# First layer's experts: bias product with 128 rows, and the eighth expert scaled by ScalarE and added by GpSimd

### What is the reference?

```python
expert_out = jnp.einsum('td,edh->teh', x, expert_w) + expert_b[None, :, :]
out = jnp.einsum('te,teh->th', combine_w, expert_out)
...
x = x + gb * _L0_ffn_ref(h, L0_ffn_gate_w, L0_ffn_gate_b, L0_ffn_expert_w, L0_ffn_expert_b)
```

### What was edited?

The bias product's operands `cwT` and `eb` get 128 rows; GpSimd sets both to zero first, and the eight real rows are written over that (the load of `eb` waits for the zeroing). VectorE skips the eighth expert, so a pair has 14 of its operations (`OWN`). ScalarE multiplies the eighth expert's PSUM columns by the token's weight into a new tile `part`, and GpSimd adds `part` to `acc` ahead of its two operations. The wait of a unit for its banks follows: the second half's banks are freed by ScalarE. The last hunks let two loads of the attention stage share one semaphore.

```diff
@@ -750,7 +750,7 @@
         W = sb("W0", [P, NE0 * P])
         gw = sb("gw0", [P, NX0])
         gb = sb("gb0", [P, NX0])
-        eb = sb("eb0", [NE0, P])
+        eb = sb("eb0", [P, P])
         rank = sb("rank0", [P, NX0])
         ranki = sb("ranki0", [P, NX0], mybir.dt.int32)
         probs = sb("probs0", [P, NT, NX0])
@@ -758,14 +758,16 @@
         top = sb("top0", [P, NT])
         den = sb("den0", [P, NT])
         cw = sb("cw0", [P, NT, NE0])
-        cwT = sb("cwT0", [NE0, NT * P])
+        cwT = sb("cwT0", [P, NT * P])
         acc = sb("acc0", [P, 2, 2, P])
+        part = sb("part0", [P, 2, 2, P])
         w_in, v_chain, ranks = sem("w_inx"), sem("v_chainx"), sem("ranks0")
         logits_ready, exp_asked, exp_done = sem("logits_ready0"), sem("exp_asked0"), sem("exp_done0")
         cw_ready, cwT_ps, cwT_ready = sem("cw_ready0"), sem("cwT_ps0"), sem("cwT_ready0")
         y_ready, y_used, seeded, x_added = sem("y_readyx"), sem("y_usedx"), sem("seeded0"), sem("x_added0")
-        bias_ps, scaled = sem("bias_ps"), sem("scaled0")
+        bias_ps, scaled, part_ready = sem("bias_ps"), sem("scaled0"), sem("part_ready")
         EH = NE0 // 2
+        OWN = 2 * NE0 - 2
         UNITS = 3
         ROUTER_SPINS = 5
 
@@ -782,22 +784,30 @@
         @block.sync
         def _(sp):
             for dst, src in ((gw[:, :], d["gw0"]), (gb[:, :], d["gb0"].to_broadcast([P, NX0])),
-                             (W[:, :], d["ew0"]), (eb[:, :], d["eb0"])):
+                             (W[:, :], d["ew0"])):
                 sp.dma_start(dst, src).then_inc(w_in, 16)
+            sp.wait_ge(ranks, 3)
+            sp.dma_start(eb[0:NE0, :], d["eb0"]).then_inc(w_in, 16)
 
         @block.gpsimd
         def _(pool):
             nc.gpsimd.iota(ranki[:, :], pattern=[[-1, NX0]], base=NX0, channel_multiplier=0).then_inc(ranks, 1)
             pool.wait_ge(ranks, 1)
             nc.gpsimd.tensor_copy(rank[:, :], ranki[:, :]).then_inc(ranks, 1)
+            nc.gpsimd.memset(eb[:, :], 0.0).then_inc(ranks, 1)
+            nc.gpsimd.memset(cwT[:, :], 0.0).then_inc(ranks, 1)
 
             for k2 in range(0, NT, 2):
                 par = (k2 // 2) % 2
-                pool.wait_ge(y_used, (k2 + 2) * NE0)
+                pool.wait_ge(y_used, (k2 // 2 + 1) * OWN)
+                pool.wait_ge(part_ready, k2 + 2)
+                nc.gpsimd.tensor_tensor(acc[:, par, :, :], acc[:, par, :, :], part[:, par, :, :], ALU.add)\
+                  .then_inc(scaled, 1)
+                pool.wait_ge(scaled, k2 + 1)
                 nc.gpsimd.tensor_tensor(acc[:, par, :, :], acc[:, par, :, :],
                                         mod[:, 0, 5 * P:6 * P].unsqueeze(1).to_broadcast([P, 2, P]), ALU.mult)\
                   .then_inc(scaled, 1)
-                pool.wait_ge(scaled, k2 // 2 + 1)
+                pool.wait_ge(scaled, k2 + 2)
                 nc.gpsimd.tensor_tensor(x[:, k2:k2 + 2, :], x[:, k2:k2 + 2, :], acc[:, par, :, :], ALU.add)\
                   .then_inc(x_added, 1)
             pool.wait_ge(x_added, NT // 2)
@@ -806,22 +816,36 @@
         def _(act):
             norm.columns_part(act, 0)
             norm.scalar_part(act, 1)
+            act.wait_ge(ranks, 4)
             for i in range(2):
                 ts = norm.part(i)
                 act.wait_ge(exp_asked, i + 1)
                 nc.scalar.activation(probs[:, ts, :], probs[:, ts, :], ACT.Exp).then_inc(exp_done, 1)
             for j in range(EARLY):
                 act.wait_ge(cwT_ps, j + 1)
-                nc.scalar.copy(cwT[:, j * BLK:(j + 1) * BLK], pm[2 + j % 2][0:NE0, :]).then_inc(cwT_ready, 1)
+                nc.scalar.copy(cwT[0:NE0, j * BLK:(j + 1) * BLK], pm[2 + j % 2][0:NE0, :]).then_inc(cwT_ready, 1)
+
+            def last_expert(k2):
+
+                unit = k2 + 1
+                act.wait_ge(y_used, (k2 // 2 + 1) * OWN)
+                for a in range(2):
+                    nc.scalar.activation(part[:, (k2 // 2) % 2, a, :],
+                                         pm[unit % UNITS * 2 + a][:, (EH - 1) * P:EH * P], ACT.Copy,
+                                         scale=cw[:, k2 + a, NE0 - 1:NE0]).then_inc(part_ready, 1)
+
             for k2 in range(0, NT, 2):
                 if k2 in late:
                     act.wait_ge(cwT_ps, EARLY + late.index(k2) + 1)
-                    nc.scalar.copy(cwT[:, late_cols(k2)], pm[7][0:NE0, 0:2 * P]).then_inc(cwT_ready, 1)
+                    nc.scalar.copy(cwT[0:NE0, late_cols(k2)], pm[7][0:NE0, 0:2 * P]).then_inc(cwT_ready, 1)
                 act.wait_ge(bias_ps, k2 // 2 + 1)
                 if k2 >= 4:
                     act.wait_ge(x_added, k2 // 2 - 1)
                 for a in range(2):
                     nc.scalar.copy(acc[:, (k2 // 2) % 2, a, :], pm[6][:, a * P:(a + 1) * P]).then_inc(seeded, 1)
+                if k2:
+                    last_expert(k2 - 2)
+            last_expert(NT - 2)
 
         @block.vector
         def _(dve):
@@ -864,9 +888,9 @@
                 for half in range(2):
                     unit = k2 + half
                     dve.wait_ge(y_ready, unit + 1)
-                    for e in range(EH):
+                    for e in range(EH - half):
                         for a in range(2):
-                            before = unit * NE0 + 2 * e + a
+                            before = k2 // 2 * OWN + half * NE0 + 2 * e + a
                             if half or e:
                                 dve.wait_ge(y_used, before - 1)
                             v.scalar_tensor_tensor(acc[:, (k2 // 2) % 2, a, :],
@@ -919,7 +943,11 @@
                 for half in range(2):
                     unit = k2 + half
                     if unit >= UNITS:
-                        pe.wait_ge(y_used, (unit - UNITS + 1) * NE0)
+                        freed = unit - UNITS
+                        if freed % 2:
+                            pe.wait_ge(part_ready, freed + 1)
+                        else:
+                            pe.wait_ge(y_used, freed // 2 * OWN + NE0)
                     for a in range(2):
                         last = mm(pm[unit % UNITS * 2 + a][:, :], hT[:, (k2 + a) * P:(k2 + a + 1) * P],
                                   W[:, half * EH * P:(half + 1) * EH * P], start=True, stop=True)
@@ -1183,7 +1211,7 @@
         placed_dve, placed_act = sem("placed_dve"), sem("placed_act")
         ones_ready, v_head, mix_clear, mixed, taken, inverted = (
             sem("ones_ready"), sem("v_head"), sem("mix_clear"), sem("mixed"), sem("taken"), sem("inverted"))
-        bo_in, gbo_ready, x_biased, wo_in = sem("bo_in"), sem("gbo_ready"), sem("x_biased"), sem("wo_in1")
+        gbo_ready, x_biased, wo_in = sem("gbo_ready"), sem("x_biased"), sem("wo_in1")
         head_out = [sem("head_out0"), sem("head_out1")]
         block = ctx.enter_context(nc.Block())
         OUT = 2 * GRP
@@ -1206,7 +1234,7 @@
 
         @block.sync
         def _(sp):
-            sp.dma_start(bo[:, :], d["bo"].to_broadcast([P, P])).then_inc(bo_in, 16)
+            sp.dma_start(bo[:, :], d["bo"].to_broadcast([P, P])).then_inc(wo_in, 16)
             sp.dma_start(wo[:, :], d["woT"]).then_inc(wo_in, 16)
             heads.load_queries(sp, 1)
             heads.load_keys(sp, 1)
@@ -1226,7 +1254,7 @@
                     store_sums(sp, h)
             for p in range(2):
                 sp.wait_ge(head_out[p], 16 * OUT * HEADS // 2)
-            sp.wait_ge(wo_in, 16)
+            sp.wait_ge(wo_in, 32)
 
         @block.gpsimd
         def _(pool):
@@ -1242,7 +1270,7 @@
             head(0, 0, False)
             heads.spread_queries(pool, 1)
             head(1, 1, False)
-            pool.wait_ge(bo_in, 16)
+            pool.wait_ge(wo_in, 32)
             nc.gpsimd.tensor_tensor(gbo[:, :], bo[:, :], mod[:, 1, 2 * P:3 * P], ALU.mult).then_inc(gbo_ready, 1)
             pool.wait_ge(gbo_ready, 1)
             for j in range(NBLK):
```

### Where does the old version spend its time?

One profiled execution on the slowest core, in us unless ns is written; L12 is line 12 of the kernel. 1 busy time (PEld: TensorE's weight loads), 2 busy tenths in 40 slices (PEclk: granted clock), 3 DMA queues, 4 the chain that ended last, 5 costly groups with the idle time before them and its releaser, 6 DMA issues. The chain is left out here.

```text
span 1716.5 us, 41766 instructions
## 1 busy us (share of the span) xinstructions
PE 1439.5 (84%) x15026; PEld 980.3 (57%) x15026; DVE 1324.3 (77%) x3652; ACT 952.4 (55%) x2207; POOL 588.5 (34%) x578
## 2 busy tenths in 40 slices
PE   4277877776799579999999999999999985889991
PEld 2266766676764235555555555555555545568870
DVE  6899999999879946666676766666676668749886
ACT  7655555555421326666666666666666654337660
POOL 0876765674103324212222211112222003373445
PEclk7688888888879789999999999999999996879995
DMA  2400000000000011211111111111111000128862
GB/s 75 141 2 1 1 1 1 1 1 1 13 1 1 19 19 29 33 31 31 32 30 31 30 25 26 28 31 32 31 31 31 5 14 9 49 82 247 248 165 90
DMA packets 150357, 71.53 MB, mean 42 GB/s; under 512 B 95234, under 2 KB 135700, under 8 KB 150164
## 3 DMA queue, kind: packets, MB, share of 16 engines
q1 hardware_dynamic: 143316, 60.42, 15.9%
q0 software_dynamic: 4096, 8.40, 1.7%
q10 hardware_dynamic: 2752, 0.26, 0.1%
HBM read 38.11 MB, written 18.35 MB: 33 GB/s over the span
## 5 line engine op out<-in xcount | busy, mean ns | idle before, releaser
L1402 DVE TENSOR_REDUCE ntop<-score 128x1 f32<-128x512 f32 x512 | 317.9, 683 | 252.3 <-PE score L1281 252.3
L1359 ACT ACTIVATE prob<-score,ntop 128x512 f32<-128x512 f32 x512 | 317.5, 687 | 269.3 <-DVE ntop L1402 269.3
L442 ACT ACTIVATE hist<-zp 128x168 f32<-128x168 f32 (+1 forms) x768 | 224.0, 313 | 171.5 <-DVE zp L408 170.9
L1317 PE MATMUL turned<-ident,prob 128*128 128x128 f32 x2048 | 268.5, 280 | 1.8 <-DVE probT L1343 1.8
L495 PEld LDWEIGHTS py<-hist,diagC 128*128 128x128 f32 x2048 | 258.1, 211 | 0.0
L495 PE MATMUL py<-hist,diagC 128*128 128x128 f32 x2048 | 257.8, 293 | 0.0
L1281 PE MATMUL score<-ks,qs 64*128 64x512 f32 x1024 | 255.6, 618 | 0.0
L1317 PEld LDWEIGHTS turned<-ident,prob 128*128 128x128 f32 x2048 | 218.9, 141 | 49.2 <-issue 28.1
L463 POOL TENSOR_TENSOR xb<-xc,Bm 128x1024 f32<-128x1024 f32 x128 | 244.7, 1948 | 1.3
L403 DVE TENSOR_TENSOR gp<-hist,Ap 128x168 f32<-128x168 f32 (+1 forms) x768 | 229.5, 328 | 14.8 <-POOL xb L463 14.8
L408 DVE TENSOR_TENSOR zp<-gp,xb 128x168 f32<-128x168 f32 (+1 forms) x768 | 232.8, 332 | 0.0
(11 more groups left out here) (310 smaller groups left out, 1605.2 us busy)
## 6 DMA issues: line engine op xcount, KB each, us to landing
w<-in_ew SPq DMA_DIRECT2D x46, 320.0 KB, 3.4
tb<-in_table SPq DMA_DIRECT2D x64, 127.1 KB
sorted_h<-nought SPq DMA_DIRECT2D x2, 2944.0 KB, 17.2
xs<-sorted_h SPq DMA_DIRECT2D x46, 128.0 KB, 3.7
sorted_y<-ysb SPq DMA_DIRECT2D x46, 128.0 KB, 3.6
ks<-k_sb SPq DMA_DIRECT2D x32, 128.0 KB
key_q<-q_sb SPq DMA_DIRECT2D x248, 8.0 KB
rel_q<-q_sb SPq DMA_DIRECT2D x248, 8.0 KB
```

Of the source, the lines that this page charges most:

```text
L442: nc.scalar.activation(hist[:, par, u, lo:hi], zp[j][:, 0:hi - lo], ACT.Tanh)\
L1317: last = nc.tensor.transpose(turned_ps[BANK[e]][:, j * P:(j + 1) * P], prob[G % 2][e][:, j * P:(j + 1) * P], ident[:, :])
L1359: nc.scalar.activation(prob[G % 2][e][:, :], score_ps[r][:, :], ACT.Exp, bias=ntop[:, G % 2, e:e + 1]).then_inc(prob_ready, 1)
L1402: v.tensor_reduce(ntop[:, G % 2, e:e + 1], score_ps[r][:, :], AX.X, ALU.max, negate=True)\
```

### What were the times without the change?

| what | value |
|---|---|
| time, median of 3 | 1723.4 us (1720.51 to 1726.09) |
| the profiled execution: span from first to last instruction | 1716.5 us |
| VectorE's loop over the experts | 503.1 to about 571.4 us |
| busy from 503 to 540 us (37.0 us) | PE 36.11, DVE 36.23, ACT 6.32, POOL 11.61 us |
| granted TensorE clock, 503 to 571.4 us | 1.00 of full speed |
| first Exp of the router on ScalarE | 485.81 us |
| GpSimd's last operation ahead of the loop | starts at 465.25 us, 0.19 us long |
| first instruction of the next stage on VectorE | 573.53 us |

### Did it help?

The edit hardly moved the run time (-0.35%).

The kernel takes 1716.32 us (median of 18 runs, 1715.06 to 1719.44), the one before 1722.87 us (18 runs). The ratio is 0.9965, 95% interval 0.9956 to 0.9974: 6.0 us less by the ratio, 4.5 to 7.6 us by the interval. The profiled execution has a span of 1714.5 us. In what follows "the stage" runs from VectorE's first step in the loop over the experts to its first operation of the next stage. It was 70.41 us (503.12 to 573.53) and is 66.02 us (504.03 to 570.05): 4.39 us less.

A forecast was written before the change was run, and what follows sets the result against it. VectorE and TensorE were taken as nearly balanced in the first layer's expert loop, with TensorE bounding it after the change. A 6.3 us gain less 1.3 us given back makes 5 us: 1718.4 us, range 1714.5 to 1723.5.

The forecast's parts named there:

- VectorE's saved steps alone would gain little.: First layer's expert loop: dropping 2 of VectorE's 16 steps per pair gains little alone, because TensorE takes over as the bound.
- the strongest way to the other side: Expert loop: bias product gaps stay, TensorE holds the pair at its old pace, only the longer tail remains: 1724.7 us.
- The gaps around the bias product are the price of switching between 8 and 128 rows.: TensorE's bias product in the expert loop: 128 rows should remove both gaps, about 0.4 us less per pair.
- TensorE then bounds the loop at about 62 us, 6.3 us less.: First layer's expert loop after the change: TensorE sets its time, about 62 us against 68.3, a gain of 6.3 us.
- The forecast's own paces: TensorE's time per pair in the expert loop with 128 rows: about 3.9 us, 4.1 with transposes.
- 1.3 us are given back at the end.: After the loop's last pair, moved work lies on the path: 0.8 us for GpSimd plus about 0.5 for ScalarE.
- GpSimd's part: After the last pair GpSimd needs two operations, 0.80 us apart, adding 0.8 us.
- ScalarE's part, 0.5 us: After the last pair ScalarE's moved work, costed like its 269 ns seed copies, adds about 0.5 us.
- The zeroing should be hidden.: GpSimd's zeroing of 4096 columns should be hidden before the weights are needed.
- The bound of 11.6 us: Zeroing of 4096 columns takes at most 16 x 0.726 = 11.6 us by GpSimd's rate.

### Why was the prediction right, and where its terms were off?

The prediction was 1718.4 us (1714.5 to 1723.5), a gain of 5 us; measured was 1716.32 us, a gain of 6.0 us by the ratio of 0.9965 (0.9956 to 0.9974). The gain is clear of noise. The range says less: its upper end lies above the 1722.87 us of the kernel before, so no change at all would have lain in it too.

**The main cause: two bounds of nearly the same pace were relieved together.** In the kernel before, the loop over the experts took 68.31 us: VectorE's 16 steps for a pair of tiles take 4.14 us when they wait for nothing, TensorE's products for it took 4.27 us, or 4.49 us where it also transposes routing weights. The change takes two steps from VectorE and about 0.4 us of gaps from TensorE in each pair; the loop falls to 62.39 us. With the 128-row bias product alone, and all steps left on VectorE, the stage (the loop and its end, up to VectorE's first operation of the next stage) fell from 70.41 to 68.33 us and VectorE ran without a wait for TensorE. With the eighth expert moved alone, and the bias product left at 8 rows, the stage rose to 71.43 us and VectorE waited 8.4 us for TensorE. Both together gave 66.02 us: 4.39 us less, where the halves by themselves add up to 1.06 us (2.08 less and 1.02 more).

**"VectorE's saved steps alone would gain little."** This held, and more: alone they gained nothing in time (ratio 1.0002, 0.9993 to 1.0011). That run is also what the prediction named as the strongest way to the other side, the gaps stay and only the longer end remains: 1.3 us more was forecast for it, and its stage took 1.02 us more. VectorE finished its 14 steps in 3.71 us and waited 0.78 us for TensorE in the pairs with transposes.

**"The gaps around the bias product are the price of switching between 8 and 128 rows."** The size held: 4.49 us a pair became 4.10 us in pairs with transposes, 3.88 us in the others, as forecast (4.1 and 3.9). The cause was put too narrowly. With 64 rows the gaps stayed in full (the 0.22 us ahead of the bias product's load in pairs with transposes, 0.63 us until the expert products start, a pair of 4.27 us without transposes); with 96 rows they were gone (0.45 us, stage 66.03 us). So it is not the count of rows by itself: 8 and 64 pay, 96 and 128 don't. The Trainium skill's page "TensorEngine Tiling (Array Packing)", section Tiling Modes, says that the array can be divided into 128, 64 or 32 rows and that changing the mode, not merely the tile, drains TensorE. This case's traces agree, if products of 8 and 64 rows run in another mode than the expert products and those of 96 rows do not: 0.64 and 0.63 us against 0.45 us from bias to expert products. The drain itself is in no row; what the rows show is that the bias product's first weight load starts 0.42 us ahead of its product with 128 rows and together with it with 8. The zero rows themselves cost nothing that shows: the mean weight load took 185 ns with 8 rows and 191 ns with 128.

**"TensorE then bounds the loop at about 62 us, 6.3 us less."** Measured 62.39 us and 5.92 us less, but the number was met in part by luck. The forecast's own paces, 4.1 us for the eight pairs with transposes and 3.9 us for the eight others, add up to 64.0 us and a gain of 4.3 us; 62 us takes 3.9 us for all sixteen. TensorE's paces came out as forecast, 4.10 and 3.88 us, but it bounded only eleven pairs, five with transposes and six without. The first five ran at VectorE's own 3.72 us, because TensorE had begun the products of three units by the time VectorE got going, and this lead stands nowhere in the prediction: 5 x 3.72 + 5 x 4.10 + 6 x 3.88 = 62.4 us. VectorE's waits for TensorE rose from 0.8 to 3.0 us, though it had less to do: from the sixth pair on TensorE is the bound, and further work taken from VectorE alone should buy little. That was not tried.

**"1.3 us are given back at the end."** Measured 1.53 us: VectorE's idle time between its last step and the next stage went from 2.11 to 3.63 us. GpSimd's part came as forecast, 0.80 us (567.22 to 568.02). The term was undersized in ScalarE's part, 0.5 us: the scaling takes 364 ns for one operation, not the 269 ns of the seed copies it was costed by, 0.77 us pass between its start and GpSimd's addition (566.45 to 567.22 us), and the end grew by about 0.7 us through it. The Trainium skill's page "ScalarE: Activation LUTs", section What ACT_TABLE_LOAD costs, says that each operand given as one value per row adds about 93 ns to an operation; the 95 ns between these two rows agree. That the end is on the path was shown in the trace: with the last pair's eighth expert left on VectorE the idle time was 2.11 us again and the stage 65.02 us, though the time (0.9963 of the kernel before) can't be told from that of the whole change.

**"The zeroing should be hidden."** It was: GpSimd set the 4096 columns in 3.51 us, from 466.45 us, far ahead of their first use at 496.12 us. The bound of 11.6 us was three times too long, without effect. The stage began 0.91 us later than before the change (504.03 and 503.12 us), but not through the zeroing: GpSimd's last operation ahead of it was already 0.93 us later (466.18 and 465.25 us).

**What stays open.** The stage accounts for 4.39 us; the times say 4.5 to 7.6 us. Between 0.1 and 3.2 us more were gained than the stage shows, and no trace places them. In the profiled executions the spans differ by 2.0 us only (1716.5 and 1714.5 us): beside the later start of the stage, the part of the program behind 1432 us was the shortest of all seven profiles in the kernel before (284.0 us, against 285.5 to 288.4 us). The spread there is as large as what is missing. One part of the change is an untested rival for it, the semaphore that two loads of the attention stage now share. All five kernels that have it gained more in time than in the stage, by 0.7 to 2.0 us (1.6 us with the whole change); the bias product alone, which doesn't have it, gained 2.2 us in time and 2.08 us in the stage. None of these differences lies far outside its own interval, which reaches 1.5 us or more either way. In the traces the attention stage took 858.0 to 859.0 us with the shared semaphore, 858.9 and 859.9 us without: too little apart to tell. The semaphore wasn't tried by itself.

### What carries over to other kernels?

When two engines pace a loop within a few per cent of one another (4.14 and 4.27 to 4.49 us a pair here), cost the change on both: work moved off one shows up as waiting unless the other gains too, and two halves that are worth 2.1 and -1.0 us alone can be worth 4.4 us together. Look at short matrix products with few contraction rows between products of 128 rows: if the timeline shows an "issue" gap ahead of their weight load (time in which the engine waited for nothing that the profile shows) and a late start of what follows, try padding with zero rows. Here 96 or 128 rows in place of 8 or 64 took about 0.4 us away each time. Look also at how far one engine is ahead when a loop begins: here the first five of sixteen pairs did not feel the slower engine. Read what a moved operation adds after the last iteration separately; there it is no longer hidden (1.5 us here).

### What did the runs show of the hardware?

- A product of 64 rows cost as much at its borders as one of 8 rows, and one of 96 rows as little as one of 128: 0.63 and 0.64 us against 0.45 us from the bias product to the next. Its weight load started together with the product at 8 and 64 rows, and 0.42 us ahead of it at 96 and 128, in pairs without transposes.
- VectorE's step on 128x128 f32 is recorded with 343 ns, but follows the one before it every 0.259 us (66.23 us for 256 steps without waits); the 0.267 us of the prediction still held waits.
- A ScalarE scaling out of PSUM with a weight per row took 364 ns where a copy of the same size took 269 ns.
